# Two layers of gated attention and feed-forward on one chip: a reordered schedule with idle matmuls, masked units, and selects that read PSUM

**Trace summary.** How to read it: one execution, slowest core, us unless ns; L and a number is a source line. 1 busy time by engine, 2 the same in 40 slices (tenths; PEclk the granted TensorE clock), 3 DMA queues, 4 the chain that set the end, 5 groups by cost and what they waited for, 6 DMA issues and landing times.

```text
span 102.5 us, 1721 instructions; the slowest of 8 cores (96.2 to 102.5 us)
## 1 busy us (share of the span) xinstructions
PE 77.9 (76%) x440; PEld 61.3 (60%) x440; DVE 74.4 (73%) x265; ACT 43.0 (42%) x76; POOL 50.2 (49%) x55
## 2 busy tenths in 40 slices
PE   3594998593399999983895779899804769949990
PEld 3463668482099997842651436678402667839990
DVE  1484584689996044241549999999999999999761
ACT  4122145493483002369448999449950002500000
POOL 5399920099400000200047995999999990740000
PEclk9999999999655555599759999999995555999999
DMA  0688989100000000000000000000000000000001
GB/s 16 163 199 211 287 293 278 40 0 6 0 3 0 0 0 0 0 0 0 0 10 3 0 0 0 3 0 0 0 0 0 0 6 0 0 0 0 0 6 51
DMA packets 5405, 4.04 MB, mean 39 GB/s; under 512 B 404, under 2 KB 5140, under 8 KB 5268
## 3 DMA queue, kind: packets, MB, share of 16 engines
q1 hardware_dynamic: 5396, 3.93, 14.2%
HBM read 3.80 MB, written 0.13 MB: 38 GB/s over the span
## 4 chain that ended last, share of the span: by engine, by line
DVE 38%; PE 34%; issue 18%; ACT 3%; DMA 2%; DVEq 1%; POOL 1%; ACTq 0%; POOLq 0%
DVE weight L1295 11%; PE work L562 6%; PE work L679 4%; PE ring L695 3%; DVE cand L1260 3%; DVE top L1229 3%; DVE xhat L1034 3%; PE work L469 2%; DVE tail L1238 2%; DMA xin<-in_x 2%; DVE second L1268 2%; DVE first L1253 2%; PE work L451 2%; PE ring L441 2%; DVE near L1274 2%
## 5 line engine op out<-in xcount | busy, mean ns | idle before, releaser
L1295 DVE SCALAR_TENSOR_TENSOR weight<-weight,theta 128x1024 f32<-128x1024 f32 (+1 forms) x16 | 27.1, 1751 | 0.1
L355 POOL TENSOR_TENSOR weight<-sim 128x1024 f32<-128x1024 f32 x8 | 20.1, 2530 | 0.0
L679 PE MATMUL summed<-ident,weight 128*128 128x128 f32 x64 | 11.1, 335 | 6.0 <-DVE weight L1295 6.0
L307 POOL TENSOR_TENSOR rstd<-var_eps,mhalf 128x2 f32<-128x2 f32 x4 | 2.8, 695 | 25.7 <-DVE var_eps L1029 17.0
L679 PEld LDWEIGHTS summed<-ident,weight 128*128 128x128 f32 x64 | 9.3, 174 | 8.0 <-issue 7.9
L679 PE MATMUL work<-ident,weight 128*128 128x128 f32 x64 | 7.5, 273 | 1.4 <-DVE weight L1295 1.4
L679 PEld LDWEIGHTS work<-ident,weight 128*128 128x128 f32 x64 | 7.1, 142 | 2.0 <-issue 1.9
L769 ACT ACTIVATE weight<-ring 128x1024 f32<-128x1024 f32 x8 | 7.8, 1022 | 0.5 <-PE ring L665 0.5
L562 PEld LDWEIGHTS work<-keysT,wqT 128*128 128x128 f32 x32 | 7.1, 333 | 0.0
L562 PE MATMUL work<-keysT,wqT 128*128 128x32 f32 x32 | 6.9, 392 | 0.0
L662 PE MATMUL ring<-pick_hm,splitT 128*128 128x512 bf16 x16 | 5.2, 410 | 1.1 <-ACT splitT L769 0.5
(11 more groups left out here) (199 smaller groups left out, 182.7 us busy)
## 6 DMA issues: line engine op xcount, KB each, us to landing
wq_in<-in_L_ffn_wq SPq DMA_DIRECT2D x1, 1024.0 KB, 9.2
down_in<-in_L_ffn_expert_down SPq DMA_DIRECT2D x1, 512.0 KB, 10.3
up<-in_L_ffn_expert_up SPq DMA_DIRECT2D x1, 512.0 KB, 7.4
ffn_in<-in_L_ffn_w_gate SPq DMA_DIRECT2D x1, 256.0 KB, 4.5
ffn_in<-in_L_ffn_w_up SPq DMA_DIRECT2D x1, 256.0 KB, 6.1
ffn_in<-in_L_ffn_w_down SPq DMA_DIRECT2D x1, 256.0 KB, 5.4
keys_in<-in_L_ffn_keys SPq DMA_DIRECT2D x1, 256.0 KB, 6.5
xin<-in_x SPq DMA_DIRECT2D x1, 128.0 KB, 2.3
```

The lines of the kernel that those rows point to most:

```text
L355: tt(weight[:, u % BUFS, :].rearrange("p (i j) -> p i j", j=NK), half[:, 0, :].unsqueeze(2).broadcast_to([P, NK, NK]), half[:, 1, :].unsqu ...
L679: last = mm(sums[t][:, c, :], weight[:, u % BUFS, c * P:(c + 1) * P], ident[:], start=(h == 0 and c % 4 == 0), stop=(h == HEADS - 1 and c ...
L1295: stt(part, part, theta[:, t, h:h + 1], part, ALU.is_ge, ALU.mult).then_inc(selected, 1)
```

**Starting point.**

- time, median of 3 runs: 104.05 us (103.71 to 104.81)
- profiled execution: span 102.5 us, the slowest of 8 cores (96.2 to 102.5 us)
- busy: PE, DVE: 77.9 us (76%), 74.4 us (73%)
- busy: ACT, POOL: 43.0 us (42%), 50.2 us (49%)
- chain that ended last: DVE 38%, PE 34%, issue 18%
- granted clock of core 0: 0.850 on average

**Reference program.**

```python
# per core: x and ctx are (256, 128); INNER 512; HEADS 8, NUM_KEYS 32, K 16
x = x + tanh(g_xattn[0]) * causal_attention(layernorm(x), ctx, ctx, WK, WV, WQ)
x = x + tanh(g_ffn[0]) * bitlinear_ffn(layernorm(x), w_gate, w_up, w_down)   # ternary weights, 8-bit activations
x = x + tanh(g_xattn[1]) * attention(layernorm(x), ctx, Wq, Wkv)
# then a layer of product keys (x_norm = rms norm of layernorm(x)):
q = (x_norm @ wq).reshape(T, HEADS, 2, 128)
sim = einsum('thpd,hkpd->pthk', q, keys)
s1, i1 = top_k(sim[0], 16); s2, i2 = top_k(sim[1], 16)
all_scores = s1[..., :, None] + s2[..., None, :]
final_scores, pk = top_k(all_scores, 16)          # of 32 * 32 = 1024 experts
hidden = gelu(einsum('td,thkd->thk', x_norm, expert_down[final_idx]))
out = einsum('thk,thkd->td', hidden * relu(final_scores), expert_up[final_idx])
x = x + tanh(g_ffn[1]) * out
```

**Modification.**

- On TensorE, matmuls of a constant tile into PSUM that nobody reads stand at many places of its order (`keep_warm`), where before there were two.
- The picking matrices, built before by eight `affine_select` of 128x1024 on GpSimd, are now built from small sums and one GpSimd addition, with two VectorE products. WK and WQ are loaded by ScalarE's queue, and wq in two halves.
- Attention goes tile by tile; the turns of wq and the first of `expert_down` come before the feed-forward matmuls, and the key folds are in eight parts between other steps.
- Candidates are 62 wide in the first round and its removal, 94 in the second.
- All 16 units have an SBUF buffer. GpSimd makes the pair sums of units 0, 1, 8, 9, 10, 11; units 0 and 1 are selected by masks (ScalarE, then a GpSimd product). A select of a unit of TensorE compares the values in PSUM and multiplies the copy in SBUF. The last two units are selected and summed in column halves.
- The product with Gelu for tile 0 moves from GpSimd to VectorE. Half of the Gelu units come ahead of the head sums, the other half between them.

```diff
-POOL_UNITS = (3, 5, 6, 8, 10, 12, 13, 14)
-POOL_SELECTS = (7,)
-BUFS = 12
+POOL_UNITS = (0, 1, 8, 9, 10, 11)
+MASKED = (0, 1)
+LAST_HALVES = ((14, 0), (15, 0), (14, 1), (15, 1))
+SELECTS = tuple((u, 0) for u in (2, 3, 4, 5, 6, 7, 12, 13, 8, 9, 10, 11)) + LAST_HALVES
+SUM_ORDER = ((2, 3, 4, 5, 6, 7, 0, 1), (12, 13, 8, 9, 10, 11, 14, 15))
...
+        slots = {u: (work[:], ring[1][:], ring[0][:])[i % 3] for i, u in enumerate(range(2, 8))}
+        slots.update({12: ring[1][:], 13: ring[0][:], 14: ring[1][:], 15: ring[0][:]})
...
             rstd_of(0)
-            nc.gpsimd.memset(pick_hm[:], 0.0).then_inc(pick_const, 1)
-            nc.gpsimd.memset(pick_lo[:], 0.0).then_inc(pick_const, 1)
-            pick_rows(0)
-            pick_rows(1)
+            pick_rows()
...
+            candidates(0)
             rstd_of(3)
-            norm_offset()
-
-            candidates(0)
-            pairs(3)
-            pairs(5)
+            normalise()
+            tail_candidates(0)
+            pairs(0)
+            pairs(1)
+            pool.wait_ge(sim_ready, SIM_PARTS[1][0])
+            pairs(8)
+            pairs(9)
             candidates(1)
-            pairs(6)
             gate_scale()
-            pairs(8)
             pairs(10)
-            pairs(12)
-            pairs(13)
-            select(7)
-            pairs(14)
-            weigh(0)
+            masked(0)
+            tail_candidates(1)
+            masked(1)
+            pairs(11)
...
+            keep_warm(6, spare_value)
+            turn_wq(0, flat(summed[:]))
+            pe.wait_ge(w_qk_ready, 2)
+            turn_wq(1, ring[1][:])
...
+            gate_and_up(0)
+            pe.wait_ge(wqT_ready, 2)
+            gate_and_up(1)
+
+            turn_down(1)
             fold_keys(0)
             fold_keys(1)
-            pe.wait_ge(wqT_ready, 2)
+            turn_ternary(bank[1], 2)
             fold_keys(2)
+            keep_warm(18, spare_fold)
+            turn_hidden(0)
+            for j in range(3, 6):
+                fold_keys(j)
             pe.wait_ge(ternT_ready, 3)
+            contract(0)
+            keep_warm(6, spare_fold)
+            turn_hidden(1)
+            turn_xs(0, 0)
...
+            sum_head(6)
+            pairs(12)
             sum_head(7)
+            pairs(13)
+            sum_head(0)
+            sum_head(1)
+            sum_head(12)
+            pairs(14)
+            sum_head(13)
             pairs(15)
             sum_head(8)
             sum_head(9)
+            project_out(0)
             sum_head(10)
             sum_head(11)
+            for u, part in LAST_HALVES:
+                sum_part(u, part, range(part * EC // 2, (part + 1) * EC // 2))
+            project_out(1)
...
-            def select(u):
+            def select(u, part=0):
...
-                for part in ([w] if u < UNITS - 1 else [w[:, 0:NE // 2], w[:, NE // 2:NE]]):
-                    stt(part, part, theta[:, t, h:h + 1], part, ALU.is_ge, ALU.mult).then_inc(selected, 1)
+                source = slots[u] if u in pe_units else w
+                cols = slice(part * NE // 2, (part + 1) * NE // 2) if u in halved else slice(0, NE)
+                stt(w[:, cols], source[:, cols], theta[:, t, h:h + 1], w[:, cols], ALU.is_ge,
+                    ALU.mult).then_inc(selected, 1)
```

More of the change, by code:

```diff
@@ L63, in flamingo_core @@
     SIM_PARTS = ((1, 2), (3, 3))
-    SLOTS = HALF + HALF // 2
+    SPLIT_FROM = (2, 4)
+    SPLIT = [HEADS - n for n in SPLIT_FROM]
+    SLOTS = max(SPLIT) + max(SPLIT) // 2
     LN_COUNT = 4
     GRID = [(0, 1, 8), (1, 2, 8), (2, 4, 5), (4, 8, 3)]
-    NC = 2 * NK + sum((b - a) * (c - 1) for a, b, c in GRID)
+    NF = NK + sum((b - a) * (c - 1) for a, b, c in GRID)
+    NC = NF + NK
     pe_units = [u for u in range(UNITS) if u not in POOL_UNITS]
-    dve_selects = [u for u in range(UNITS) if u not in POOL_SELECTS]
+    halved = {u for u, _ in LAST_HALVES}
+    chosen = lambda u, part=0: SELECTS.index((u, part)) + 1
     x_t = x.rearrange("(n p) d -> p n d", p=P)
@@ L403, in _, with keep_warm @@
             mm, turn = nc.tensor.matmul, nc.tensor.transpose
-            def keep_warm(times):
+            def keep_warm(times, to):
                 for _ in range(times):
-                    mm(summed[:, 0, :], warm_in[:], warm_in[:], start=True, stop=True, skip_group_check=True)
+                    mm(to, warm_in[:], warm_in[:], start=True, stop=True, skip_group_check=True)
+            spare_sum = summed[:, 7, :]
+            spare_value = ring[1][:, 512:512 + P]
+            spare_fold = bank[0][:, 384:512]
             def fold(layer):
@@ L434, in project @@
             def project(layer):
[L436 to L441, removed]
-                   start=True, stop=True).then_inc(kq_mm, 1)
[L444 to L449, removed]
-                        masked = layer == 0 and q == k
-                        last = mm(o, queries[:, q * P:(q + 1) * P], its_keys[:, k * P:(k + 1) * P], start=True,
-                                  stop=not masked)
-                        if masked:
-                            last = mm(o, identb[:], causal[:], start=False, stop=True)
-                    last.then_inc(scores_mm, 1)
@@ L457, in turn_probs @@
[L457 to L471 removed]
+                pe.wait_ge(w_qk_ready, 1)
@@ new lines, in scores_tile, with turn_probs, attend @@
+            def scores_tile(q):
+                pe.wait_ge(kqT_ready, q + 2)
+                mm(scored[1][q][:, 0:SEQ], kqT[:, q * P:(q + 1) * P], ctxT[:], start=True, stop=True).then_inc(scores_mm, 1)
+            def turn_probs(layer, q):
+                pe.wait_ge(probs_ready, layer * T + q + 1)
+                for k in key_tiles(layer, q):
+                    last = turn(summed[:, 4 * q + k, :], probs[:, q, k * P:(k + 1) * P], ident[:])
+                last.then_inc(probs_turned, 1)
+            def attend(layer, q):
+                pe.wait_ge(v_ready, layer + 1)
+                pe.wait_ge(probsT_ready, layer * T + q + 1)
+                for k in key_tiles(layer, q):
+                    last = mm(scored[layer][q][:, SEQ:SEQ + P], probsT[:, q, k, :], v[:, layer, k, :],
+                              start=(k == 0), stop=(k == key_tiles(layer, q)[-1]))
+                last.then_inc(pv_mm, 1)
@@ L544, in _ @@
-            last.then_inc(hq_turned, 1)
-            pe.wait_ge(keysT_ready, 1)
-            pe.wait_ge(abs_summed, 3)
-            mm(bank[1][:, 0:1], ones[:], w_abs[:, 2:3], start=True, stop=True).then_inc(abs_mm, 1)
-            pe.wait_ge(v_ready, 2)
-            pe.wait_ge(w_qk_ready, 2)
-            pe.wait_ge(hqT_ready, 1)
-            for t in range(T):
-                for i, done in ((0, gate_mm), (1, up_mm)):
-                    mm(ring[t][:, i * INNER:(i + 1) * INNER], hqT[:, t * P:(t + 1) * P], ffn_ternT[:, i, :],
-                       start=True, stop=True).then_inc(done, 1)
@@ L557, in fold_keys @@
             def fold_keys(j):
-                for c in range(HP // 4 * j, HP // 4 * (j + 1)):
+                if j in (0, 4):
+                    pe.wait_ge(wqT_ready, 1 + j // 4)
+                for c in range(2 * j, 2 * j + 2):
                     h, q = divmod(c, 2)
@@ L564, in fold_keys, with gate_and_up @@
                 last.then_inc(keys_folded, 1)
-            def turn_down(j):
-                pe.wait_ge(experts_in, 16)
-                for i in range(4):
-                    last = turn(summed[:, 4 * j + i, :], down_in[:, 4 * j + i, :], ident[:])
-                last.then_inc(down_turned, 1)
+            def gate_and_up(t):
+                for i, done in ((0, gate_mm), (1, up_mm)):
+                    if t == 0:
+                        pe.wait_ge(ternT_ready, i + 1)
+                    mm(ring[t][:, i * INNER:(i + 1) * INNER], hqT[:, t * P:(t + 1) * P], ffn_ternT[:, i, :],
+                       start=True, stop=True).then_inc(done, 1)
             def turn_hidden(t):
@@ L579, in turn_hidden, with contract @@
                 last.then_inc(hh_turned, 1)
-            turn_ternary(bank[1], 2)
-            pe.wait_ge(wqT_ready, 1)
-            turn_wq(flat(summed[:]), 1)
-            fold_keys(0)
-            fold_keys(1)
-            pe.wait_ge(wqT_ready, 2)
-            fold_keys(2)
-            pe.wait_ge(ternT_ready, 3)
-            for t in range(T):
-                turn_hidden(t)
-            fold_keys(3)
-            for t in range(T):
+            def contract(t):
+                pe.wait_ge(silu_ready, T)
                 pe.wait_ge(hhT_ready, t + 1)
@@ L599, in _, with turn_down @@
                 last.then_inc(down_mm, 1)
-            for t in range(T):
-                turn_xs(0, t)
-            turn_down(0)
-            project(1)
-            turn_down(1)
+            def turn_down(j):
+                pe.wait_ge(experts_in, 16)
+                for i in range(4):
+                    last = turn(summed[:, 4 * j + i, :], down_in[:, 4 * j + i, :], ident[:])
+                last.then_inc(down_turned, 1)
```

(243 more changed lines are left out.)

690 lines of the change are left out of this document (327 added, 363 removed).

**Outcome.** The kernel now needs 21.6% less time.

The kernel after takes 82.1 us (median of 6 runs, 81.31 to 83.38), the kernel before 103.89 us in the same comparison; the ratio is 0.784, with a 95% interval of 0.7785 to 0.7895. The gain is 22 us, the forecast was 14.5 us (89.5 us) and its range ended at 84.5 us.

A forecast was written before the change was run, and what follows sets the result against it. It took TensorE at the lower clock to bound about 28 to 40 us, and VectorE, its selects stretched by GpSimd, 53 to 97 us. Sum: 104.05 - 5 - 2 - 1.5 - 6 = 89.5 us, range 84.5 to 95.5.

The forecast's parts named there:

- the clock in the feed-forward part: Feed-forward stretch of about 12 us, TensorE at the lower clock: at the full clock it should lose about 5 us.
- fewer GpSimd operations ahead of it: First 28 us: fewer GpSimd operations on the picking matrices free VectorE from stretched small steps, about 2 us.
- attention by tile: Before the similarities: the first similarity can start without waiting for tile 1, about 1.5 us.
- 6 in selection: Selection: VectorE needs about 36 us instead of 44, selects with a PSUM operand not queueing; 6 of 8 us granted.
- All of the start: Everything before selection: clock, fewer GpSimd operations and attention by tile together take 8.5 us off the start of selection.
- the narrower first rounds: Selection: VectorE's other work is narrower in the first rounds, part of needing about 36 us instead of 44.
- The rivals: Selection: TensorE as rival limit, some 35 us; at worst its clock falls in gaps, 106 us; slower given 0.03.
- TensorE would become the limit of selection: Selection: head sums, pair units, Gelu matmuls and output fill some 35 us of TensorE, so 6 of 8 us granted.
- this would bring the clock down: Selection: held-back head sums leave gaps, the clock falls, each sum costs 2 us; 106 us in all; slower given 0.03.

**Why the prediction was wrong: the right terms, the early ones half their size.**

The kernel went from 104 to 82 us, 22 us faster; 14.5 us were forecast, by four terms: 5 us for the clock in the feed-forward part, 2 for fewer GpSimd operations ahead of it, 1.5 for attention by tile, 6 in selection.

**The main cause.** VectorE and GpSimd wait for each other, and the new kernel takes away most of the occasions. With the picking matrices built by eight affine selects on GpSimd again, and the selects reading both operands from SBUF again, and all else as in the new kernel, it took 94.2 us instead of 82.0: 12 of the 22 us. (94.2 us is the fastest of four executions; its median core took 90.9 us, that of the new kernel 78.8 to 79.1 us.) Each alone cost 7 us (88.9 us with the old matrices, 89.0 us with the selects from SBUF). In these numbers is also the clock that TensorE lost while it waited.

**The step that failed: the 2 us for fewer GpSimd operations ahead of the feed-forward part.** The prediction took them for a small gain, and took the low clock behind them for a separate term. With the old matrices put back into the new kernel, that kernel lost 7 us; with the new matrices alone in the old kernel it took 98.6 instead of 104.2 us, 5.6 us less. All of the start was forecast to gain 8.5 us and gained 15.9: the first maxima of the similarities moved from 52.7 to 36.7 us. By stretches of core 0:

- To the rounded input of the feed-forward part: 2 us forecast, 5.3 measured (25.2 to 20.0 us). Building the matrices the old way in the new kernel puts this input 5.0 us later: two operations of normalising take 2.68 us instead of 0.60, and two of 128x2 take 2.27 instead of 0.36. The trace of the kernel before had it in the open, with pairs of operations at 2.68 and 2.39 us ahead of this input and one at 1.61 us right behind it. Against their times in the kernel after, that is (2.68 - 0.60) + (2.39 - 0.48) = 4.0 us ahead of the input and 1.61 - 0.36 = 1.25 us behind it. The credit depends on the order around it: with the new matrices alone in the old order the input came only 2.7 us earlier, so in the step from old to new the order and the loads have a part in the 5.3 us.
- From there to the feed-forward result of tile 0: 5 forecast, 7.5 measured (15.1 to 7.6 us). The clock's share was sized rightly for the old order: idle matmuls added to the kernel before, and nothing else, shortened this stretch by 5.4 us and the kernel by 4.8 us (99.4 us). With the new matrices alone it took 9.0 us on the cores whose clock stayed at 1.00, against 9.8 with the idle matmuls, and the new kernel takes 7.7: about 0.8 us more is the matrices and 1.3 the order. Missing was also that the low clock follows in part from the first point: with the new matrices alone, no idle matmul added, the clock in the kernel before rose from 0.50 to 0.70 on core 0 in the window 30 to 40 us.
- From the result to the first maxima: 1.5 forecast, 3.2 measured (12.3 to 9.1 us). Three cores of the kernels with the old order and one change had a granted clock of 1.00 through this stretch, and took 11.1 us. So about 1.2 us are the clock, which I had not counted here, and about 2.0 the order, of which attention by tile is the largest change; it was not run by itself.

**Selection: 6 forecast, 6.6 measured** (44.1 to 37.5 us from the first maxima to the last select). The mechanism was the one named: a select with one operand in PSUM does not queue behind GpSimd. Only its operand's place was changed in the run that showed it: five selects beside GpSimd's pair sums took 9.35 us instead of 1.28 us each, the last select ended 6.5 us later, and the kernel took 89.0 us. That the size came out so close is partly luck. This one change is worth as much as the whole forecast term, and the narrower first rounds brought nothing up to the first select, which comes 11.1 us after the first maxima, where it was 10.6. The Trainium skill, "SBUF — State Buffer", section "Who interferes with whom", has the rule: a VectorE instruction with two SBUF inputs contends with a GpSimd instruction that reads SBUF, and one with at most one such input, outside the two-port modes, does not. The traces agree, with the 9.35 us and the 1.28 us. The same section lists `tensor_scalar` among the operations that can take the shared pair of ports by a two-port mode and `tensor_reduce` as one that never contends on trn2. Here two `tensor_scalar` on 128x128 together went from 0.60 to 2.68 us beside GpSimd's fills, and the reduction of 128x512 took 0.67 us beside an affine select and 0.69 alone.

**The rivals.** That TensorE would become the limit of selection was right: it works almost without a gap from 62.7 us on, after waiting for the second masked unit. That this would bring the clock down did not happen: the granted clock is 1.00 on seven of eight cores. The idle matmuls pay for themselves: with 14 of their 16 groups taken out the median core took 80.7 to 81.0 us instead of 78.8 to 79.1. So in the new kernel they are worth about 2 us, and in the old order about 5, where they were added alone.

**What stays open.** 12 us are the two causes of queueing, about 2 the idle matmuls in the new order. If these add, the other 8 are in the order, the loads, the narrower rounds and the new split of units between the engines together. None of these was taken out by itself; only for the order do the stretches at equal clock above show a part, 1.3 and about 2.0 us.

**What to carry to other kernels.**

Before sizing a change, list every VectorE operation that is longer than the same operation elsewhere in the trace, and see what GpSimd runs beside it; add up the excesses on the chain, small operations too (in the kernel before one of 128x8 took 1.88 us beside a pair sum, and 0.20 us elsewhere in the same trace). Not all of it comes back: 4.0 us of excess ahead of a step gave 2.7 us in the old order. Then ask what the waiting engine starves: a gap at TensorE costs twice when the clock falls after it. Compare the cores of one run as well: four of eight kept most of their clock in the kernel before and took about 4 us less. Where VectorE's selects had to run beside GpSimd, one operand left in PSUM was enough to part them.

**What was not expected of the hardware.**

The stretching goes both ways: with the selects reading both operands from SBUF, GpSimd's four additions of 128x56 went from 1.07 to 4.02 us. It looks like waiting for whole instructions: the step of 128x8 that took 1.88 us ended at 84.47 us, and GpSimd's pair sum beside it at 84.44 us. And idle matmuls do not hold the clock by being there: with all of them in place but VectorE made late by the old picking matrices, TensorE was idle for 1.82 and, 1.2 us of work later, for 1.75 us, and the granted clock of the window 20 to 30 us was 0.83 instead of 1.00. The Trainium skill, "TensorE: Matmul & The Clock Gate", section "What's actually happening", says the gate opens and closes by how busy the array has been lately; the trace agrees, with that fall behind those gaps.
